# Token attention: probability blocks moved through DRAM instead of sixteen SBUF-to-SBUF moves, and five smaller edits beside it

## The chip, the cores and the metric

One Trainium2 chip, one of its cores. The metric is the device time of the whole kernel in microseconds; the kernel before takes 1877.18 us, the median of three runs (1874.96 to 1879.22).

## What is computed

A two-layer language model tower over 16 sequences of 256 tokens, width 256. Five blocks follow one another, each added to the residual H: token attention with its MLP, rotary attention, a quantised MLP, a recurrent mix, a ternary MLP. The change is in the first block alone, of which this is the core:

```python
x = emb[tokens] + pos_emb[jnp.arange(s)][None, :, :]
x = layer_norm(x, ln1_g, ln1_b)
Q = (x @ Wq + bq).reshape(b, s, N_HEADS, D_HEAD).transpose(0, 2, 1, 3)   # 16 heads of 64; K and V alike
logits = jnp.einsum('bnsd,bntd->bnst', Q, K) / math.sqrt(D_HEAD)
causal = jnp.triu(jnp.full((s, s), NEG, jnp.float32), k=1)
pad_mask = jnp.where(tokens == PAD_TOKEN, NEG, 0.0)
logits = logits + causal[None, None, :, :] + pad_mask[:, None, None, :]
probs = jax.nn.softmax(logits, axis=-1)
attn = jnp.einsum('bnst,bntd->bnsd', probs, V)
attn_out = attn @ Wo + bo
x = x + layer_norm(attn_out, ln2_g, ln2_b)
h = jax.nn.gelu(layer_norm(x, ln3_g, ln3_b) @ W1 + b1, approximate=False)
x = x + (h @ W2 + b2)
```

Everything in this block is float32.

## The kernel before

The token attention runs over 16 batches of 256 tokens. A batch has four steps (`DOUBLES`), u = 0 to 3, and a step handles four heads: two pairs (i) of two heads (h). Steps are numbered s = 4b + u. Batch 0 and batch 15 are written out, the fourteen between them run in a hardware loop of seven turns with two batches each (`batches`). Each engine has its own program; the order on each is written out by hand in its `batch` function, and the engines meet at semaphores. PSUM banks are handed out by the table `ROOMS`; `claim` waits until the bank is free, `settled` and `emptied` wait until it has been read or filled.

In step s TensorE (PE) does, in this order: the scores of step s (L304), in u = 3 also the four transposes of the next batch's x (L270), the V projection (L292), the QK projection for the step that follows (L282), the output projection of the attention of step s - 3 (L346), and PV, which is probabilities times V, for step s - 2 (L335). VectorE (DVE) adds the mask to the scores of step s and takes their minimum (L402), normalises the probabilities of step s - 1 (L416, L420), transposes them in blocks of 32 x 32 into the tile `st` (L431), and brings Q of the next step from PSUM (L410). In u = 3 it also reads the output projection psO of the batch before (L459) ahead of the normalisation, and `out_proj` of u = 0, the next to write psO, waits for that read (`ao_read`). ScalarE (ACT) does the exponentials (L553) and the other PSUM evacuations: xT (L570), V (L582), K (L589), PV (L562).

The block transpose leaves each 32 x 32 block turned, but in the partitions of its queries. PV needs the keys on the partitions, so the blocks have to change partitions: block (g, j) goes from partitions g\*32... of `st` to partitions j\*32... of `pT`. That is what the SP queue's `moves(s)` does, with sixteen DMAs of 64 KB a step (L244), once both halves of step s have been transposed (semaphore `turned`):

```python
for g in range(QB):
    for j in range(QB):
        sp.dma_start(pT[j * 32:(j + 1) * 32, par, :, g, :], st[g * 32:(g + 1) * 32, par, :, j, :]
                     ).then_inc(moved[u], 16)
```

PV of step s waits for all sixteen (`moved[u]`). Steps 62 and 63 take another way: PE transposes them (L318) and ACT brings them into `pT` (L577).

Ahead of the steps, GpSimd (POOL) issues 32 gathers of embedding rows (L698), one after the other, and only then enters its batch program, whose first work is the sum of the embedding and the position for batch 1 (L668). SP loads the weights of the attention in the meantime, then the token rows of batches 1 to 15, broadcast to all partitions (`tokb`, 1.9 MB, lying over `pT`), and the weights of the MLP (`lead`, L838). DVE turns those rows into pad masks for all the batches in a single instruction (L498), and POOL adds the causal mask to them for each batch (`masks`, L634). The loads for the later blocks start when the last batch's residual is done.

The functions that the change touches, with the lines of the profile:

Of the kernel before, what the change touches and what calls it, by code (L numbers as in the profile page):

```python
# [8 lines left out]
F32 = mybir.dt.float32  # L9
# [65 lines left out]
MOVES = QB * QB  # L75
# [41 lines left out]
def token_attention(nc, sem, a, H, ident, mhalf):  # L117

    with ExitStack() as ctx:
# [38 lines left out]
        st = sb("st", [P, 2, NT, QB, 2 * P], F32)  # L158
# [16 lines left out]
        first_loaded, consts, c_chain, pads_loaded, rest_loaded = (s_(n) for n in ("first_loaded", "consts", "c_chain", "pads_loaded", "rest_loaded"))  # L175
# [5 lines left out]
        d_prep, d_tail, pads_ready, p_prep, p_tail = (s_(n) for n in ("d_prep", "d_tail", "pads_ready", "p_prep", "p_tail"))  # L181
        xe_ready, turned = s_("xe_ready"), s_("turned")
        moved = [s_(f"moved{u}") for u in range(DOUBLES)]
        d_passed, p_passed = s_("d_passed"), s_("p_passed")
# [5 lines left out]
                (g2[:, :], row(a["ln2_g"])), (b2[:, :], row(a["ln2_b"])), (bo[:, :], row(a["bo"])),  # L190
                (tokb[:, 1:B, :], row(a["x"][1:B, :]))]
# [18 lines left out]
        def sync(sp, lead):  # L210
# [13 lines left out]
            sp.dma_start(tokb[:, 0, :], row(a["x"][0, :])).then_inc(pads_loaded, 16)  # L224
# [21 lines left out]

            sp.wait_ge(pads_ready, 2)
            for s in range(B * DOUBLES - 2):
                moves(s)

        def tensor(pe, lead):
# [34 lines left out]
            def v_proj(b, u, first):  # L286
# [22 lines left out]
            def p_transposes(s, par, turn, at_step):  # L309

                for i in range(2):
                    need(pe, pn_ready, 2 * s + i + 1)
                    for h in range(HP):
                        out, done = claim("T%d.%d" % (at_step, 2 * i + h), turn)
                        lanes = out[:, :].rearrange("p (c t a) -> p c t a", t=NT, a=32)
                        for t in range(NT):
                            for k in range(NT):
                                m = pe.transpose(lanes[:, k * QB:(k + 1) * QB, t, :],  # L318
                                                 pr[:, par, i, h * NT + t, k * P:(k + 1) * P], ident[:, :])
                        m.then_inc(done, 1)  # L320

            def pv(b, u, turn, at_step, turned_by=None):
# [5 lines left out]
                else:  # L328
                    need(pe, moved[u], 16 * MOVES * (b + 1))
# [22 lines left out]
            def batch(b, par, first, final):  # L352
                for u in range(DOUBLES):
# [7 lines left out]
                    elif not final:  # L361
                        qk_proj(b + 1, 0, b, u, False)
                    else:
                        p_transposes(B * DOUBLES - 2, 0, b, u)
                    if not first or last_step:
# [3 lines left out]
                        out_proj(b if last_step else b - 1, (u - 3) % DOUBLES, turn, step_)  # L369
                    if not first or u > 1:  # L370
# [15 lines left out]
        def vector(dve, lead):  # L386
# [36 lines left out]
            def turn_blocks(b, u):  # L423

                s, par = b * DOUBLES + u, u % 2
                if not isinstance(b, int) or s > 1:
                    inside, v = two_before(b, u)
                    need(dve, moved[v], 16 * MOVES * (inside + 1))
# [49 lines left out]
            def batch(b, par, first, final):  # L478
                for u in range(DOUBLES):
# [16 lines left out]
                    if first and u == 0:  # L496
                        dve.wait_ge(rest_loaded, REST_LOADED)
# [2347 lines left out]
```

## Time and profile before

| | |
|---|---|
| median of three runs | 1877.18 us |
| the profiled execution: its own time | 1876.84 us |
| its span in the trace | 1874.9 us |
| busy: PE, DVE, ACT, POOL | 1679.0, 1368.8, 1144.7, 553.6 us |
| token attention steps in that execution | from about 60 to about 811 us |

The span runs from the first instruction to the last; the 1.9 us between it and the run's own time lie around it. In the views, a line such as `L304 PE MATMUL` names the source line, the engine and the operation; "x16" behind a timeline row is the number of instructions merged into it, and square brackets hold the engine's idle time ahead of the row and what ended it. SPq is the queue of SyncE, which issues DMAs.

### The profile page before, as it was taken

How to read it: one execution, taken by the hardware profiler on the slowest of the kernel's cores; microseconds unless marked ns; L12 is line 12 of the kernel's file. 1: busy time of each engine (PE TensorE's matmuls, PEld its weight loads, DVE VectorE, ACT ScalarE, POOL GpSimd, SP SyncE). 2: the span in 40 equal slices, each digit the busy share in tenths (PEclk: the TensorE clock that was granted, in tenths of full speed). 3: DMA queues.
4: the chain of work that ended last, by engine and by line, in shares of the span. 5: the costliest groups of instructions: out<-in, count | busy, mean ns of one | idle time of the engine just before them, and what ended most of it. 6: DMA issues, size and time to landing. Idle time of an engine off the chain costs nothing. (4 is left out here: it accounts for less than half of the span.)

```text
span 1874.9 us, 35773 instructions
## 1 busy us (share of the span) xinstructions
PE 1679.0 (90%) x10658; PEld 1218.1 (65%) x10658; DVE 1368.8 (73%) x4455; ACT 1144.7 (61%) x3232; POOL 553.6 (30%) x851
## 2 busy tenths in 40 slices
PE   4499999999999999999999799999998667999887
PEld 3377777777777777766666467777775235887444
DVE  2578888888888888735224378888886789899786
ACT  1355555555555555532322288888887777786897
POOL 6312222222222222120000233333331413343454
PEclk9799999999999999999999899999999888999999
DMA  8533333333333333340000000000000000000001
GB/s 245 99 87 91 90 90 90 91 90 90 90 90 90 90 90 90 88 183 8 1 1 1 1 2 1 0 0 0 0 0 1 1 1 1 1 1 1 18 35 40
DMA packets 96579, 93.07 MB, mean 50 GB/s; under 512 B 18896, under 2 KB 93264, under 8 KB 96080
## 3 DMA queue, kind: packets, MB, share of 16 engines
q1 hardware_dynamic: 94928, 87.60, 17.1%
q0 software_dynamic: 1536, 4.20, 1.4%
q8 instruction: 40, 0.66, 0.1%
q14 instruction: 75, 0.61, 0.1%
HBM read 22.52 MB, written 4.19 MB: 14 GB/s over the span
## 5 line engine op out<-in xcount | busy, mean ns | idle before, releaser
L553 ACT ACTIVATE t_pr<-t_sm,t_nmx 128x256 f32<-128x256 f32 x512 | 253.1, 496 | 108.7 <-DVE t_nmx L402 108.7
L402 DVE CUSTOM_DVE_ANT_0 t_sm<-t_ring,t_mask 128x256 f32<-128x256 f32 x512 | 181.6, 420 | 147.4 <-PE t_ring L304 128.9
L282 PE MATMUL t_ring<-t_xT,t_wqk 128*128 128x256 f32 x1024 | 234.8, 383 | 12.5 <-ACT t_xT L570 12.5
L282 PEld LDWEIGHTS t_ring<-t_xT,t_wqk 128*128 128x128 f32 x1024 | 194.8, 191 | 44.7 <-ACT t_xT L570 18.5
L562 ACT ACTIVATE t_at<-t_ring,t_bv 128x256 f32<-128x256 f32 x128 | 53.7, 470 | 204.8 <-PE t_ring L335 204.8
L420 DVE TENSOR_SCALAR t_pr<-t_pr,t_rsu 128x256 f32<-128x256 f32 x512 | 155.5, 376 | 0.0
L304 PE MATMUL t_ring<-t_qk 64*128 64x256 f32 x1024 | 129.5, 393 | 28.1 <-DVE t_qk L410 26.1
L985 ACT ACTIVATE m_hid<-m_psH,m_bias 128x512 f32<-128x512 f32 x64 | 44.0, 687 | 175.5 <-PE m_psH L906 175.5
L335 PE MATMUL t_ring<-t_pT,t_vs 128*64 128x256 f32 x1024 | 124.6, 385 | 26.3 <-DMA t_pT<-t_st 22.8
L431 DVE STREAM_TRANSPOSE t_st<-t_pr 128x1024 f32<-128x1024 f32 x124 | 146.5, 1218 | 0.0
L1733 ACT ACTIVATE r_pr<-r_sm,r_nmx 128x256 f32<-128x256 f32 x256 | 130.2, 509 | 14.2 <-DVE r_nmx L1607 14.2
L304 PEld LDWEIGHTS t_ring<-t_qk 64*128 64x128 f32 x1024 | 95.0, 189 | 61.4 <-DVE t_qk L410 26.5
L292 PE MATMUL t_ring<-t_wv,t_xT 128*128 128x256 f32 x512 | 126.1, 389 | 0.0
L1605 DVE CUSTOM_DVE_ANT_0 r_sm<-r_psS,kr_mask 128x256 f32<-128x256 f32 x256 | 106.7, 417 | 24.2 <-PE r_psS L1453 21.0
L906 PE MATMUL m_psH<-m_xT,m_w 128*128 128x512 f32 x256 | 121.2, 596 | 3.4 <-ACT m_xT L977 3.4
L346 PE MATMUL t_psO<-t_wo,t_at 128*128 128x256 f32 x512 | 121.6, 380 | 0.9 <-ACT t_at L562 0.9
L916 PE MATMUL m_psO<-m_w,m_hid 128*128 128x256 f32 x512 | 121.2, 380 | 0.0
L916 PEld LDWEIGHTS m_psO<-m_w,m_hid 128*128 128x128 f32 x512 | 96.2, 190 | 37.8 <-issue 23.4
L335 PEld LDWEIGHTS t_ring<-t_pT,t_vs 128*64 128x64 f32 x1024 | 70.0, 136 | 76.0 <-issue 50.1
L627 POOL TENSOR_SCALAR t_rs<-t_mv 128x2 f32<-128x2 f32 x32 | 7.9, 248 | 372.0 <-DVE t_mv L468 255.3
L292 PEld LDWEIGHTS t_ring<-t_wv,t_xT 128*128 128x128 f32 x512 | 92.1, 190 | 26.4 <-issue 16.4
L346 PEld LDWEIGHTS t_psO<-t_wo,t_at 128*128 128x128 f32 x512 | 97.4, 191 | 14.7 <-ACT t_at L562 1.5
(315 smaller groups left out, 3924.1 us busy)
## 6 DMA issues: line engine op xcount, KB each, us to landing
t_pT<-t_st SPq DMA_DIRECT2D x992, 64.0 KB, 2.0
out_dram<-b_res SPq DMA_DIRECT2D x16, 256.0 KB, 2.1
m_w<-in_mlp_W_dram SPq DMA_DIRECT2D x2, 1024.0 KB, 24.1
m_braw<-in_ter_w_dram SPq DMA_DIRECT2D x2, 1024.0 KB, 12.2
t_tokb<-in_tok_x_dram SPq DMA_DIRECT2D x1, 1920.0 KB
t_wqk<-in_tok_Wq_dram SPq DMA_DIRECT2D x4, 256.0 KB, 4.2
t_wqk<-in_tok_Wk_dram SPq DMA_DIRECT2D x4, 256.0 KB, 5.2
t_wv<-in_tok_Wv_dram SPq DMA_DIRECT2D x4, 256.0 KB, 5.9
```

The costliest lines, as they stand in the source:

```text
L282: m = pe.matmul(out[:, i * T:(i + 1) * T], wqk[:, u, j, k, i * P:(i + 1) * P], xT[:, k, :], start=(k == 0), stop=(k == KB - 1))
L292: m = pe.matmul(out[:, t * 2 * P:(t + 1) * 2 * P], xT[:, k, t * P:(t + 1) * P], wv[:, u, k, :], start=(k == 0), stop=(k == KB - 1))
L304: m = pe.matmul(outs[h][0][:, t * T:(t + 1) * T], qk[h * DH:(h + 1) * DH, i, 0, t * P:(t + 1) * P], qk[h * DH:(h + 1) * DH, i, 1, :], star ...
L335: m = pe.matmul(out[h * DH:(h + 1) * DH, i * T:(i + 1) * T], vs[:, u, k, c:c + DH], pT[:, u % 2, k, :, c:c + DH].rearrange("p g (t a) -> p ...
L346: m = pe.matmul(psO[:, t * D:(t + 1) * D], at[:, i, t * P:(t + 1) * P], wo[:, 2 * u + i, :], start=(u == 0 and i == 0 and t == 0), stop=(u ...
L402: m = dve.tensor_tensor_reduce(sm[:, i, j, :], ps_in[:, t * T:(t + 1) * T], mask[:, par, t, :], -1.0, UNSET, ALU.add, ALU.min, nmx[:, i, j ...
L420: m = dve.tensor_scalar(pr[:, par, i, j, :], pr[:, par, i, j, :], rsu[:, i, j:j + 1], None, ALU.mult)
L431: dve.transpose(st[:, par, :, :, i * P:(i + 1) * P].rearrange("p k j (h a) -> p h (k j) a", a=32), pr[:, par, i, :, :].rearrange("p h (c a ...
L553: m = nc.scalar.activation(pr[:, par, i, j, :], sm[:, i, j, :], ACT.Exp, bias=nmx[:, i, j:j + 1], scale=-1.0, accum_out=su[:, par, i, j:j ...
L906: m = pe.matmul(psH[:, j % 2, :], w1[:, kb, j * P:(j + 1) * P], xT[:, kb, :], start=(kb == 0), stop=(kb == KB - 1))
L916: m = pe.matmul(psO[:, t, :], hid[:, j % 2, t * P:(t + 1) * P], w2[:, j, :], start=(j == 0 and t % 2 == 0), stop=(j == FB - 1), skip_group ...
L1733: nc.scalar.activation(pr[:, par, h, 0:T], sm[:, par, h, 0:T], ACT.Exp, bias=nmx[:, par, h, 1:2], scale=-1.0, accum_out=su[:, 1, blk, h, f ...
```

## The change

It does the following:

1. `moves(s)`: four stores, one for each group of 32 query partitions, put the whole `st` of the step into an internal DRAM tensor `blocks`; SP waits for the four (`parted[u]`), and one load brings 1 MB back into `pT`, 8 KB to a partition. `moved[u]` now counts one DMA a step. `st` and `pT` have their block and key-half dimensions swapped.
2. Keys are split into even and odd ones instead of first and second half: the block transpose on DVE reads every second element, V's projection reads every second column of xT, and the PE transposes of steps 62 and 63 read and write accordingly.
3. Pad rows come batch by batch: a 128 KB broadcast load for each batch, and POOL (DVE for batch 0) makes the pad mask of one batch at a time. The one load of 1.9 MB and the one large instruction L498 go.
4. The six loads of the MLP's weights leave the start; one each is issued after `moves(s)` of s = 5 to 10.
5. PE order in the last step of a batch: the QK projection for the next batch comes after the output projection instead of before it.

```diff
-        with nc.sbuf_tensor("t_tokb", [P, B, T], I32) as tokb:
-            pass
-        pT = sb("pT", [P, 2, NT, QB, 2 * P], F32)
-        pads = sb("pads", [P, B, T], F32)
+        tokb = sb("tokb", [P, 2, T], I32)
+        pT = sb("pT", [P, 2, QB, NT, 2 * P], F32)
+        pads = sb("pads", [P, T], F32)
...
-        st = sb("st", [P, 2, NT, QB, 2 * P], F32)
+        st = sb("st", [P, 2, QB, NT, 2 * P], F32)
...
+        blocks = nc.dram_tensor("t_blocks", (2, QB, 32, QB, NT * 2 * P), F32, kind="Internal").ap()
...
-            sp.dma_start(tokb[:, 0, :], row(a["x"][0, :])).then_inc(pads_loaded, 16)
+            def token_row(b):
+
+                if b > 1:
+                    sp.wait_ge(pads_ready, b - 1)
+                sp.dma_start(tokb[:, b % 2, :], row(a["x"][b, :])).then_inc(row_loaded[b % 2], 16)
+
+            token_row(0)
...
-            lead()
+            token_row(1)
...
                 for g in range(QB):
-                    for j in range(QB):
-                        sp.dma_start(pT[j * 32:(j + 1) * 32, par, :, g, :], st[g * 32:(g + 1) * 32, par, :, j, :]
-                                     ).then_inc(moved[u], 16)
-
-            sp.wait_ge(pads_ready, 2)
+                    sp.dma_start(blocks[par, :, :, g, :].rearrange("j b c -> b j c"),
+                                 st[g * 32:(g + 1) * 32, par, :, :, :].rearrange("p j k c -> p j (k c)")).then_inc(parted[u], 16)
+                sp.wait_ge(parted[u], 16 * QB * (s // DOUBLES + 1))
+                sp.dma_start(pT[:, par, :, :, :].rearrange("p g k c -> p (g k c)"),
+                             blocks[par].rearrange("j b g c -> (j b) (g c)")).then_inc(moved[u], 16)
+
             for s in range(B * DOUBLES - 2):
                 moves(s)
+                if s % DOUBLES == 0 and 2 <= s // DOUBLES + 2 < B:
+                    token_row(s // DOUBLES + 2)
+                if DOUBLES < s <= DOUBLES + len(lead):
+                    dst, src = lead[s - DOUBLES - 1]
+                    sp.dma_start(dst, src).then_inc(lead_loaded, 16)
...
-                        m = pe.matmul(out[:, t * 2 * P:(t + 1) * 2 * P], xT[:, k, t * P:(t + 1) * P], wv[:, u, k, :],
+                        m = pe.matmul(out[:, t * 2 * P:(t + 1) * 2 * P], xT[:, k, :].rearrange("p (m t) -> p t m", t=NT)[:, t], wv[:, u, k, :],
...
-                                          pT[:, u % 2, k, :, c:c + DH].rearrange("p g (t a) -> p t g a", a=32),
+                                          pT[:, u % 2, :, k, c:c + DH].rearrange("p g (t a) -> p t g a", a=32),
...
                         qk_proj(b, u + 1, b, u, first)
-                    elif not final:
-                        qk_proj(b + 1, 0, b, u, False)
-                    else:
+                    elif final:
                         p_transposes(B * DOUBLES - 2, 0, b, u)
...
                         out_proj(b if last_step else b - 1, (u - 3) % DOUBLES, turn, step_)
+                    if last_step and not final:
+                        qk_proj(b + 1, 0, b, u, False)
...
-                    dve.transpose(st[:, par, :, :, i * P:(i + 1) * P].rearrange("p k j (h a) -> p h (k j) a", a=32),
-                                  pr[:, par, i, :, :].rearrange("p h (c a) -> p h c a", a=32)).then_inc(turned, 1)
+                    dve.transpose(st[:, par, :, :, i * P:(i + 1) * P].rearrange("p j k (h a) -> p h j k a", a=32),
+                                  pr[:, par, i, :, :].rearrange("p h (j b k) -> p (h j) k b", b=32, k=NT)).then_inc(turned, 1)
...
-                    if first and u == 0:
-                        dve.wait_ge(rest_loaded, REST_LOADED)
-                        dve.tensor_scalar(pads[:, 1:B, :], tokb[:, 1:B, :], 0.0, NEG, ALU.is_equal, ALU.mult
-                                          ).then_inc(pads_ready, 1)
...
-            def masks(b, par):
-
+            def masks(b, par, turn):
+
+                need(pool, mask_ready, b)
+                carried(pool, p_passed)
+                need(pool, row_loaded[par], turn)
+                carried(pool, p_passed)
+                pool.tensor_scalar(pads[:, :], tokb[:, par, :], 0.0, NEG, ALU.is_equal, ALU.mult).then_inc(pads_ready, 1)
+                need(pool, pads_ready, b + 1)
+                carried(pool, p_passed)
                 for t in range(NT):
-                    m = pool.tensor_tensor(mask[:, par, t, :], causal[:, t, :], pads[:, bass.ds(b, 1), :], ALU.add)
+                    m = pool.tensor_tensor(mask[:, par, t, :], causal[:, t, :], pads[:, :], ALU.add)
                 m.then_inc(mask_ready, 1)
...
-                    if first:
-                        pool.wait_ge(pads_ready, 2)
-                    masks(b + 1, 1 - par)
+                    masks(b + 1, 1 - par, (b + 1) * 8 + (16 if par else 8))
...
-            def lead():
-                for dst, src in loads:
-                    sp.dma_start(dst, src).then_inc(weights, 16)
-
```

## Rows read from the trace of the kernel before

**Rows 1.** The page's busy line: us, share of the span, instructions.

```profile
PE 1679.0 (90%) x10658; PEld 1218.1 (65%) x10658; DVE 1368.8 (73%) x4455; ACT 1144.7 (61%) x3232; POOL 553.6 (30%) x851
```

**Rows 2.** Waits between 100 and 780 us: total us, times, longest.

```profile
PE t_ring L335 <- DMA t_pT<-t_st: 22.8, 32, 1.6
PE t_ring L282 <- ACT t_xT L570: 10.9, 14, 0.8
PE t_ring L335 <- issue: 0.9, 1, 0.9
```

**Rows 3.** Timeline of PE around one batch: start, us, group, idle ahead.

```profile
477.91 1.95 PE L335 MATMUL t_ring<-t_pT,t_vs 128*64 128x256 f32 x16 [0.90 <-DMA t_pT<-t_st]
...
489.34 1.95 PE L335 MATMUL t_ring<-t_pT,t_vs 128*64 128x256 f32 x16 [0.45 <-DMA t_pT<-t_st]
...
500.33 1.95 PE L335 MATMUL t_ring<-t_pT,t_vs 128*64 128x256 f32 x16
...
507.30 3.69 PE L282 MATMUL t_ring<-t_xT,t_wqk 128*128 128x256 f32 x16 [0.78 <-ACT t_xT L570]
...
512.65 1.95 PE L335 MATMUL t_ring<-t_pT,t_vs 128*64 128x256 f32 x16
...
524.91 1.95 PE L335 MATMUL t_ring<-t_pT,t_vs 128*64 128x256 f32 x16 [1.28 <-DMA t_pT<-t_st]
```

**Rows 4.** Timeline of DVE in the same batch.

```profile
475.15 2.36 DVE L431 STREAM_TRANSPOSE t_st<-t_pr 128x1024 f32<-128x1024 f32 x2
...
486.19 2.37 DVE L431 STREAM_TRANSPOSE t_st<-t_pr 128x1024 f32<-128x1024 f32 x2
...
506.30 0.75 DVE L459 TENSOR_TENSOR t_ao<-t_psO,t_bo 128x256 f32<-128x256 f32 x2
...
510.72 2.37 DVE L431 STREAM_TRANSPOSE t_st<-t_pr 128x1024 f32<-128x1024 f32 x2
513.00 0.83 DVE L410 TENSOR_SCALAR t_qk<-t_ring,t_bq 128x256 f32<-128x256 f32 x2
```

**Rows 5.** SP: its waits, then DMA issues (KB each, median us to landing).

```profile
SPq L244 <- DVE t_st L431: 81.4, 61, 3.2
...
t_pT<-t_st SPq DMA_DIRECT2D x992, 64.0 KB, 2.0
out_dram<-b_res SPq DMA_DIRECT2D x16, 256.0 KB, 2.1
...
kr_cosT<-in_rot_cos_dram SPq DMA_DIRECT2D x1, 512.0 KB, 3.5
```

**Rows 6.** SP's two issuing lines: duration in ns, least, median, most.

```profile
L244 SPq DMA_DIRECT2D t_pT<-t_st x992: 585/597/1462, 66.9 to 791.3; - x199
...
L2435 SPq DMA_DIRECT2D out_dram<-b_res x16: 372/372/393, 1763.2 to 1871.2; - x16
```

**Rows 7.** Windows: busy of each engine, granted clock, DMA share, GB/s.

```profile
400.00:500.00 100.00, 95.06 (x551) 74.33 (x549) 81.38 (x291) 55.76 (x189) 24.34 (x34) 1.00 0.35 91
...
829.00:831.00 2.00, 2.00 (x13) 1.79 (x12) 2.00 (x5) 0.21 (x1) 0.64 (x1) 1.00 0.99 415
```

**Rows 8.** Timeline of the start, and PE's first wait for blocks.

```profile
32.70 2.16 DVE L498 TENSOR_SCALAR t_pads<-t_tokb 128x3840 f32<-128x3840 int32 x1 [0.30 <-DMA t_tokb<-in_tok_x_dram]
...
32.97 2.70 POOL L698 DMA_INDIRECT H<-in_tok_emb_dram,t_index  x1 [0.30 <-issue]
35.98 0.95 POOL L698 DMA_INDIRECT H<-in_tok_emb_dram,t_index  x1 [0.30 <-issue]
...
58.25 0.75 DVE L438 BATCH_NORM_STATS2 t_st<-t_xe 128x6 f32<-128x256 f32 x2 [23.39 <-POOL t_xe L668]
...
78.77 1.95 PE L335 MATMUL t_ring<-t_pT,t_vs 128*64 128x256 f32 x16 [2.07 <-issue]
```

**Rows 9.** Groups by line from 100 to 780 us: busy, mean ns.

```profile
L292 PEld LDWEIGHTS t_ring<-t_wv,t_xT 128*128 128x128 f32 x464 | 83.4, 190 | 23.6 <-issue 14.6
```

**Rows 10.** Timeline of POOL: the step ahead of x1, with its idle time.

```profile
490.03 1.42 POOL L640 TENSOR_TENSOR t_x<-t_xe,t_g 128x256 f32<-128x256 f32 x2 [8.11 <-DVE t_xe L450]
```

More of the change, by code:

```diff
@@ L174, in token_attention @@
         tok_loaded, indexed, i_chain, gathered0, gathered1, gathered = (s_(n) for n in ("tok_loaded", "indexed", "i_chain", "gathered0", "gathered1", "gathered"))
-        first_loaded, consts, c_chain, pads_loaded, rest_loaded = (s_(n) for n in ("first_loaded", "consts", "c_chain", "pads_loaded", "rest_loaded"))
+        first_loaded, consts, c_chain, rest_loaded = (s_(n) for n in ("first_loaded", "consts", "c_chain", "rest_loaded"))
         qk_loaded = [s_(f"qk_loaded{u}") for u in range(DOUBLES)]
@@ L181, in token_attention @@
         d_prep, d_tail, pads_ready, p_prep, p_tail = (s_(n) for n in ("d_prep", "d_tail", "pads_ready", "p_prep", "p_tail"))
+        row_loaded = [s_(f"row_loaded{i}") for i in range(2)]
         xe_ready, turned = s_("xe_ready"), s_("turned")
         moved = [s_(f"moved{u}") for u in range(DOUBLES)]
+        parted = [s_(f"parted{u}") for u in range(DOUBLES)]
+        blocks = nc.dram_tensor("t_blocks", (2, QB, 32, QB, NT * 2 * P), F32, kind="Internal").ap()
         d_passed, p_passed = s_("d_passed"), s_("p_passed")
@@ L189, in token_attention @@
         rest = [(bv[:, :], a["bv"]), (wo[:, :, :], a["Wo"].rearrange("(m p) n -> p m n", p=P)),
-                (g2[:, :], row(a["ln2_g"])), (b2[:, :], row(a["ln2_b"])), (bo[:, :], row(a["bo"])),
-                (tokb[:, 1:B, :], row(a["x"][1:B, :]))]
+                (g2[:, :], row(a["ln2_g"])), (b2[:, :], row(a["ln2_b"])), (bo[:, :], row(a["bo"]))]
         FIRST_LOADED, REST_LOADED = 16 * len(first_loads), 16 * len(rest)
@@ L208, in two_before, with sync @@
             return (b, u - 2) if u > 1 else (b - 1, u + DOUBLES - 2)
-        def sync(sp, lead):
+        def sync(sp, lead, lead_loaded):
             def qk_weights(u):
@@ L314, in p_transposes @@
                         out, done = claim("T%d.%d" % (at_step, 2 * i + h), turn)
-                        lanes = out[:, :].rearrange("p (c t a) -> p c t a", t=NT, a=32)
+                        lanes = out[:, :].rearrange("p (g k t a) -> p k t g a", k=NT, t=NT, a=32)
                         for t in range(NT):
                             for k in range(NT):
-                                m = pe.transpose(lanes[:, k * QB:(k + 1) * QB, t, :],
-                                                 pr[:, par, i, h * NT + t, k * P:(k + 1) * P], ident[:, :])
+                                keys = pr[:, par, i, h * NT + t, :].rearrange("p (m k) -> p k m", k=NT)
+                                m = pe.transpose(lanes[:, k, t], keys[:, k], ident[:, :])
                         m.then_inc(done, 1)
@@ L328, in pv @@
                 else:
-                    need(pe, moved[u], 16 * MOVES * (b + 1))
+                    need(pe, moved[u], 16 * (b + 1))
                 out, done = claim("PV%d" % at_step, turn)
@@ L427, in turn_blocks @@
                     inside, v = two_before(b, u)
-                    need(dve, moved[v], 16 * MOVES * (inside + 1))
+                    need(dve, moved[v], 16 * (inside + 1))
                 for i in range(2):
                     dve.wait_ge(pn_ready, 2 * s + i + 1)
-                    dve.transpose(st[:, par, :, :, i * P:(i + 1) * P].rearrange("p k j (h a) -> p h (k j) a", a=32),
-                                  pr[:, par, i, :, :].rearrange("p h (c a) -> p h c a", a=32)).then_inc(turned, 1)
+                    dve.transpose(st[:, par, :, :, i * P:(i + 1) * P].rearrange("p j k (h a) -> p h j k a", a=32),
+                                  pr[:, par, i, :, :].rearrange("p h (j b k) -> p (h j) k b", b=32, k=NT)).then_inc(turned, 1)
             def prep_stats(b):
@@ L516, in vector @@
             dve.tensor_copy(index[:, :], tokf[:, :]).then_inc(indexed, 1)
-            dve.wait_ge(pads_loaded, 16)
-            dve.tensor_scalar(pads[:, 0, :], tokb[:, 0, :], 0.0, NEG, ALU.is_equal, ALU.mult).then_inc(pads_ready, 1)
+            dve.wait_ge(row_loaded[0], 16)
+            dve.tensor_scalar(pads[:, :], tokb[:, 0, :], 0.0, NEG, ALU.is_equal, ALU.mult).then_inc(pads_ready, 1)
             dve.wait_ge(pads_ready, 1)
@@ L521, in vector @@
             for t in range(NT):
[L522 removed]
+                m = dve.tensor_tensor(mask[:, 0, t, :], causal[:, t, :], pads[:, :], ALU.add)
             m.then_inc(mask_ready, 1)
@@ L846, in main @@
                 sp.wait_ge(late_loaded, LATE)
-            return lead, main
+            return main
         def gpsimd(pool):
@@ L1178, in vector @@
             return lead, main
-        return dict(sync=sync, tensor=tensor, vector=vector, scalar=scalar, gpsimd=gpsimd)
+        return dict(loads=loads, weights=weights, sync=sync, tensor=tensor, vector=vector, scalar=scalar, gpsimd=gpsimd)
 def token_phases(nc, sem, a, mlp, H, ahead, ctx, rotary):
@@ L1195, in _ @@
             def _(sp):
-                lead, main = ffn["sync"](sp)
-                att["sync"](sp, lead)
+                main = ffn["sync"](sp)
+                att["sync"](sp, ffn["loads"], ffn["weights"])
                 main()
```

4 lines of the change are left out of this document (1 added, 3 removed).

## The prediction

> **What bounds the kernel now.** I read the busy line first [rows 1]: PE is busy for 90% of the span, and all that the change touches lies in the attention steps. There the waits say what PE lacks [rows 2]: of 680 us it waited 22.8 + 0.9 us ahead of PV for the moved blocks (58 steps, so 14.5 batches) and 10.9 us ahead of the QK projection for xT, and for nothing else. So PE sets the pace, and these two waits, with the start, are all that can be won without making its work shorter. The timeline of one batch shows where they fall [rows 3]: from PV of u = 0 at 477.91 to the next at 524.91 are 47.0 us, 11.75 a step; PV waits 0.90 or 1.28 in u = 0 and 0.45 in u = 1, and the QK projection 0.78 in u = 3.
>
> Why are the blocks late? SP issues sixteen DMAs a step of 597 ns each [rows 6] and waits for DVE only 81.4 / 61 = 1.33 us a step [rows 5]. (11.75 - 1.33) / 16 = 0.65 us is thus the distance between two issues, and the trip from the end of the block transposes to the last landing is L = 0.1 + 15 x 0.65 + 2.0 (landing, rows 5) = 11.85 us. SP is almost full, and the trip is almost all issuing.
>
> How long may the trip be? I take the end of the transposes from [rows 4] and PV's start without its wait from [rows 3].
> - Transposed in u = 3: 510.72 + 2.37 = 513.09; PV 524.91 - 1.28 = 523.63. Budget 10.54.
> - Transposed in u = 0: 477.51; PV 488.89, which includes the 0.90 waited at 477.91. Budget 10.48.
> - Transposed in u = 1: 488.56; PV 500.33 - 0.45. Budget 11.32.
> - Transposed in u = 2: PE's step is longer here (500.33 to 512.65 is 12.32, against 10.99 from 489.34), so 12.65.
>
> A wait in u = 0 also gives the next step more time, so a batch waits W = (L - 10.54) + (L - 11.32), each term nothing when negative. For L = 11.85 that is 1.84; measured were 23.7 / 14.5 = 1.63. The model fits the rows and I use it below.
>
> **The moves.** Removed: 15 x 0.65 us of issuing. Added: a trip in two legs.
>
> First leg, four stores. Issuing: no row shows a store from 32 partitions; the nearest are 372 ns (a 256 KB store) and 597 ns (a block move) [rows 6], so three distances of 0.4 to 0.65. Landing of a 256 KB store: 2.1 us [rows 5]. If issuing limits, the leg is 0.1 + 3 x 0.4 + 2.1 = 3.4 us. If data does: the block moves reach 91 GB/s at a DMA share of 0.35 and the late weight loads 415 at 0.99 [rows 7], so 256 to 420 GB/s for full engines and 4.1 or 2.5 us for 1 MB; with some 1.8 us around the data (2.0 less the little that a 64 KB move needs) the leg is 4.4 to 6.0. The runs here are 2 KB, between the two, so I take 3.3 + 1.8 + 0.1 = 5.2.
>
> Second leg, the load of 1 MB after SP's wait: 512 KB landed after 3.5 us [rows 5]; another 512 KB at 415 GB/s are 1.3. With 0.1 for the wait, 4.9.
>
> L = 5.2 + 4.9 = 10.1 us; from below 3.4 + 4.9 = 8.3, from above 6.0 + 4.9 = 10.9. At 10.1 no step of the loop waits: the 22.8 + 0.9 go. The first PV, at 78.77, waited 2.07 [rows 8], so its budget is 11.85 - 2.07 = 9.8, and 0.3 of the wait is left. Gain 23.7 + 1.8 = 25.5 us. If data sets L = 10.9, W = 0.36 a batch, and 6 us come back. What hides the trip is PE's own work between transposes and PV; beyond 10.5 us each microsecond shows.
>
> SP now waits inside `moves` for its stores. Behind that wait stand only the load and later moves, and with about 5 us from its start to the load's issue out of 11 it isn't the bound. DVE waits for `moved` two steps back before it overwrites `st`; that was PV's condition one step earlier, so it adds nothing.
>
> The Trainium skill has a rule that speaks against this ("SBUF — State Buffer", Door 1: The DMA port swizzle): 32 partitions reach only eight of the sixteen DMA ports, some 218 GB/s at best. By an estimate from that page the stores' data would take 4.8 us, L would be about 11.6, W 1.3 and the time some 20 us longer than in my sum. No row shows a DMA from 32 partitions that is limited by its data, so the trace neither bears it out nor speaks against it.
>
> **Even and odd keys.** Nothing is added in count. DVE's transposes (2.37 us for two, rows 4) read with a step of 8 bytes, and so do the weight loads of the V projection, 190 ns each [rows 9] under matmuls that start 0.23 us apart (sixteen in 3.69 us, rows 3). No row here has such a step. From below: no cost, as the number of elements is the same. From above: twice the time. For the transposes that is +2.4 us a step, for the weight loads 2 x 0.19 - 0.23 = +0.15 each, 1.2 a step. I take nothing, since 1024 elements in 1.18 us are slow beside the same engine's 3840 in 2.16 [rows 8], so reading is not what limits it. The Trainium skill says ("SBUF — State Buffer", Door 1, the note on 16-byte cachelines) that an access pattern is free while two hits fall on a line, which a step of 8 bytes in float32 still meets; by it also the sum gets nothing.
>
> **PE's order in u = 3.** The QK projection waited 0.78 for ACT's xT [rows 3]. The output projection comes first now, but `ao_read` holds it: DVE reads psO from 506.30 to 507.05 [rows 4], the V projection ended at 507.30 - 0.78 = 506.52. It starts at about 507.19 instead of 507.30. So 0.11 is won, not 0.78: 14 x 0.11 = 1.5 us, bounds 0 and 10.9. Q and K for the next scores come 1.8 us later, ahead of PV, which ran from 512.65 for 1.95; K's evacuation fits under it, Q's comes after DVE's transposes anyhow, at 513.00 [rows 4].
>
> **Pad rows.** DVE's large instruction ran at 32.70 for 2.16 us; the gather beside it took 2.70 instead of 0.95 [rows 8]. All 32 gathers stand in a row ahead of POOL's sum for batch 1, on which DVE waited 23.39 us and everything behind it. So 1.75 us go from the path: bounds 0 and 2.2. The new POOL instruction in each batch (as the 0.71 us of its neighbours, or twice that) comes ahead of x1, where POOL waited 8.11 us [rows 10]: hidden. The row loads of 128 KB are small.
>
> **MLP weights.** They leave a start that waits for gathers, not for DMA bandwidth: no gain. In steps 5 to 10 two of them are 1 MB, 2.5 to 4.1 us of the engines behind the step's load. The second may delay the next step's stores by 1 us against slack of 0.4. Cost 1 us, bounds 0 and 3.
>
> **Sum.** 1876.84 - 25.5 - 1.5 - 1.75 + 1 = 1849.1. That execution lies 0.3 us under the median, so I say 1849.
>
> **Rivals.**
> 1. *The trip fits only in part.* The stores' data run below the block moves' 256 GB/s, or land late, and L is 10.5 to 11.9: W up to 1.9. For it: the margin is only 0.4 us, and no row shows the DRAM round trip. Time 1850 to 1876; at L = 11.6, 14.5 x 1.34 + 1.5 = 21 us over my sum, 1870. The port rule of the Trainium skill ("SBUF — State Buffer", Door 1) would end here.
> 2. *The trip is longer than the old one.* At each PV PE waits for the load. It decides from L = 11.9, just over the old trip, where the other 2 us of gains are used up. At L = 13, W = 4.1 against the 1.84 that the same model gives for before: 14.5 x 2.3 = +33, less those 2, 1908. Against it: a store of 256 KB landed in 2.1 us and loads reached 415 GB/s.
> 3. *The 8-byte step costs.* Doubled transposes would use up DVE's slack: Q is evacuated after them, by 513.00 + 0.83 = 513.83 in u = 3 and 489.4 in u = 1, and the scores start when PV ends, at about 514.5 and 490.8 [rows 3, 4]. Of 2.4 us 1.7 come up in u = 3 and 1 in each other step: 4.7 x 15 = 70 less the 28 gained, 1919. Doubled weight loads: 63 x 1.2 = 75 of PE time, alike.
> 4. *The change does little at DMA:* something else holds PV as soon as the blocks are early (Q is evacuated by 489.4, the scores come at 490.8, a margin of 1.4): 1865 to 1877.
> 5. *More is won:* the new order hides all of xT's wait: 1839.
>
> **Chances.** My forecast 0.56 (1844 to 1853 by itself), rival 1 0.17, rival 2 0.08, rival 3 0.11, rival 4 0.04, rival 5 0.04. The range 1838 to 1880 leaves out rivals 2 and 3, 0.19. What a measurement can tell from no change is about 0.2%, 3.8 us. Faster: 0.56 + 0.15 + 0.03 + 0.04 = 0.78. Within 0.2%: 0.03. Slower: 0.19.
>
> **What would show it.** Right: PE's waits ahead of PV from 100 to 780 us under 2 us, a batch in 45.2 us, four stores and a load per step on SP, the load landing under 10.5 us after the transposes; the gather of 2.70 us gone and POOL's sum at about 55.2; a wait of about 0.65 ahead of the output projection in u = 3, ended by DVE. Wrong: waits for `pT` in every u = 0, a transpose over 1.3 us, weight loads of V over 200 ns, or waits of the scores on Q.

## The result

The changed kernel takes 1856.32 us, the median of four runs (1855.42 to 1857.73), against 1876.71 us before. The ratio is 0.9892, with a 95% interval of 0.9878 to 0.9906: 20.4 us faster, where 28 were forecast. The direction, the range and most of the terms held; one term, the length of the trip through DRAM, was too short by 0.9 us up to the start of PV, and that alone is more than the difference.

The profiled execution took 1855.42 us with a span of 1853.6. Its busy line, answering [rows 1], shows the same work in less time:

```profile
PE 1677.3 (90%) x10658; PEld 1220.3 (66%) x10658; DVE 1367.5 (74%) x4454; ACT 1145.6 (62%) x3232; POOL 568.5 (31%) x866
```

The waits of PE between 100 and 765 us (total, times, longest), answering [rows 2]. The wait ahead of PV has shrunk from 23.7 to 9.1 us, but has not gone; the one ahead of the QK projection is replaced by one ahead of the output projection, which DVE ends:

```profile
PE t_psO L358 <- DVE t_ao L471: 9.2, 14, 0.7
PE t_ring L347 <- DMA t_pT<-t_blocks: 8.9, 22, 1.1
...
PE t_ring L347 <- issue: 0.2, 1, 0.2
```

The timeline of PE over one batch, answering [rows 3]. From PV of u = 1 at 339.23 to the next at 384.99 are 45.8 us instead of 47.0. These two still wait, 0.37 and 0.58 us, and PV of u = 0 at 373.43 doesn't; the output projection in u = 3 waits 0.66 and the QK projection behind it nothing:

```profile
339.23 1.95 PE L347 MATMUL t_ring<-t_pT,t_vs 128*64 128x256 f32 x16 [0.37 <-DMA t_pT<-t_blocks]
...
357.00 1.96 PE L358 MATMUL t_psO<-t_wo,t_at 128*128 128x256 f32 x8 [0.66 <-DVE t_ao L471]
358.80 3.62 PE L294 MATMUL t_ring<-t_xT,t_wqk 128*128 128x256 f32 x16
...
373.43 1.95 PE L347 MATMUL t_ring<-t_pT,t_vs 128*64 128x256 f32 x16
...
384.99 1.95 PE L347 MATMUL t_ring<-t_pT,t_vs 128*64 128x256 f32 x16 [0.58 <-DMA t_pT<-t_blocks]
```

DVE's transposes and its read of psO in that batch, answering [rows 4]:

```profile
347.51 2.37 DVE L443 STREAM_TRANSPOSE t_st<-t_pr 128x1024 f32<-128x1024 f32 x2
...
356.11 0.75 DVE L471 TENSOR_TENSOR t_ao<-t_psO,t_bo 128x256 f32<-128x256 f32 x2
...
360.25 2.36 DVE L443 STREAM_TRANSPOSE t_st<-t_pr 128x1024 f32<-128x1024 f32 x2
```

SP's queue beside them: four stores, a pause, one load. The transposes end at 347.51 + 2.37 = 349.88, and the load is issued at 355.82. So the first leg takes 5.94 us. Below it stands how the DMAs land, answering [rows 5]: the load after 4.8 us.

```profile
349.91 2.70 SPq L249 DMA_DIRECT2D t_blocks<-t_st  x4
355.82 0.34 SPq L252 DMA_DIRECT2D t_pT<-t_blocks  x1
```

```profile
t_blocks<-t_st SPq DMA_DIRECT2D x248, 256.0 KB, 4.1
t_pT<-t_blocks SPq DMA_DIRECT2D x62, 1024.0 KB, 4.8
```

Where the time of the stores goes is seen in windows (answering [rows 7]; the last three numbers are granted clock, DMA share and GB/s). The window at 347 holds a load. The last one spans nearly all the data of the four stores, 1 MB in 4.8 us, and the four before it are single microseconds within it. Both kinds keep the DMA engines busy, but the stores move half as much in the same time:

```profile
347.00:348.00 1.00, 1.00 (x6) 0.87 (x6) 1.00 (x4) 0.83 (x3) 0.00 (x0) 1.00 1.03 434
...
351.38:352.38 1.00, 1.00 (x12) 0.52 (x10) 0.00 (x0) 0.24 (x1) 0.00 (x0) 1.00 1.01 213
352.38:353.38 1.00, 1.00 (x12) 0.91 (x10) 0.04 (x1) 0.60 (x2) 0.00 (x0) 1.00 0.92 184
353.38:354.38 1.00, 1.00 (x10) 0.65 (x9) 1.00 (x5) 0.16 (x1) 0.00 (x0) 1.00 1.00 303
354.38:355.38 1.00, 1.00 (x8) 0.92 (x6) 1.00 (x7) 1.00 (x5) 0.00 (x0) 1.00 0.77 209
...
350.70:355.50 4.80, 4.80 (x39) 3.58 (x36) 2.15 (x13) 2.12 (x7) 0.00 (x0) 1.00 0.90 219
```

The start, answering [rows 8]. No gather takes over 0.95 us any more, POOL's sum for batch 1 begins at 54.97 instead of 56.95, the scores behind it at 66.20 instead of 67.64, and the first PV waits 0.97 instead of 2.07:

```profile
54.97 1.27 POOL L683 TENSOR_TENSOR t_xe<-H,t_pos 128x512 f32<-128x512 f32 x1
...
66.20 3.78 PE L316 MATMUL t_ring<-t_qk 64*128 64x256 f32 x16 [25.23 <-DVE t_qk L422]
...
76.43 1.95 PE L347 MATMUL t_ring<-t_pT,t_vs 128*64 128x256 f32 x16 [0.97 <-issue]
```

The balance up to the first up-projection of the MLP (811.10 us before, 792.49 after: 18.6 us): PE's idle time ahead of PV over the whole kernel fell from 26.3 to 10.6, which is 15.7; that ahead of the two projections fell from 12.5 + 0.9 to 0.8 + 10.2, which is 2.4, of which 0.5 come back because their matmuls are busy that much longer; the start gave 1.4; PE's transposes of the last two steps take 0.7 back (0.4 for what they now read and write, the rest for the granted clock, see the last section). That makes 18.3. Behind that point the two profiled executions differ by 2.7 us. The change has nothing there, and the same stretch takes 1060.8 to 1064.0 us in the profiled executions of the experiments, so I don't count it. What is left between these 18.3 us of two executions and the 20.4 of the medians has no row.

### The profile page after: what moved, and what is told of

Its sections match the earlier page's. It is cut to its first block and busy times, and to the rows that moved or that the text cites. A ratio compares the mean times of both kernels' runs of the same rounds, so it can differ in the third digit from the quotient of the medians.

```text
span 1853.6 us, 35163 instructions
## 1 busy us (share of the span) xinstructions
PE 1677.3 (90%) x10658; PEld 1220.3 (66%) x10658; DVE 1367.5 (74%) x4454; ACT 1145.6 (62%) x3232; POOL 568.5 (31%) x866
## 5 line engine op out<-in xcount | busy, mean ns | idle before, releaser
L316 PEld LDWEIGHTS t_ring<-t_qk 64*128 64x128 f32 x1024 | 95.0, 189 | 60.5 <-issue 26.3
L347 PE MATMUL t_ring<-t_pT,t_vs 128*64 128x256 f32 x1024 | 124.6, 385 | 10.6 <-DMA t_pT<-t_blocks 8.9
L358 PE MATMUL t_psO<-t_wo,t_at 128*128 128x256 f32 x512 | 123.5, 384 | 10.2 <-DVE t_ao L471 9.2
L915 PE MATMUL m_psH<-m_xT,m_w 128*128 128x512 f32 x256 | 121.2, 596 | 3.4 <-ACT m_xT L986 3.4
L925 PE MATMUL m_psO<-m_w,m_hid 128*128 128x256 f32 x512 | 121.2, 380 | 0.0
```

The source lines that it names most:

```text
L316: m = pe.matmul(outs[h][0][:, t * T:(t + 1) * T], qk[h * DH:(h + 1) * DH, i, 0, t * P:(t + 1) * P], qk[h * DH:(h + 1) * DH, i, 1, :], star ...
L358: m = pe.matmul(psO[:, t * D:(t + 1) * D], at[:, i, t * P:(t + 1) * P], wo[:, 2 * u + i, :], start=(u == 0 and i == 0 and t == 0), stop=(u ...
L915: m = pe.matmul(psH[:, j % 2, :], w1[:, kb, j * P:(j + 1) * P], xT[:, kb, :], start=(kb == 0), stop=(kb == KB - 1))
L925: m = pe.matmul(psO[:, t, :], hid[:, j % 2, t * P:(t + 1) * P], w2[:, j, :], start=(j == 0 and t % 2 == 0), stop=(j == FB - 1), skip_group ...
```

## The experiments

Throughout, "trip" is the time from the end of a step's second block transpose to the start of its PV, in those steps in which PV waited for the blocks; the figures are medians over these steps, each worked out from the timelines of DVE and PE. As it is seen only where PV waited, in the last two rows it is that of the five and the two slowest steps. "Landed" is the time from the same end to the landing of the step's last load (or move), the median over all the steps from 4 to 59; PV starts 0.1 to 0.2 us behind a landing for which it waited. "Waits ahead of PV" are PE's, from 100 to 765 us (before: 100 to 780). Times are medians; ratios are to the kernel before, run on the same chip. The edits are shown in part: the counts of the semaphores that go with them are left out.

| kernel | trip, us | landed, us | waits ahead of PV, us | time, us | ratio (95% interval) |
|---|---|---|---|---|---|
| before | 11.8 | 11.62 | 23.7 | 1876.71 | |
| changed | 11.0 | 10.78 | 9.1 | 1856.32 | 0.9892 (0.9878 to 0.9906) |
| old moves | 11.7 | 11.46 | 22.2 | 1870.12 | 0.9967 (0.9954 to 0.9979) |
| a fifth store | 11.7 | 11.43 | 20.3 | 1868.91 | 0.9961 (0.9947 to 0.9975) |
| store order 0, 2, 1, 3 | 10.6 | 10.36 | 4.9 | 1851.89 | 0.9870 (0.9853 to 0.9886) |
| load by group | 10.5 | 10.32 | 3.7 | 1851.55 | 0.9874 (0.9854 to 0.9895) |
| old PE order | 11.0 | 10.75 | 9.0 | 1858.34 | 0.9905 (0.9888 to 0.9921) |
| weights at the start | 11.0 | 10.77 | 9.3 | 1856.35 | 0.9889 (0.9872 to 0.9905) |
| early read of psO | 11.0 | 10.75 | 14.3 | 1852.46 | 0.9870 (0.9853 to 0.9886) |
| order + early read | 10.6 | 10.37 | 10.1 | 1847.75 | 0.9849 (0.9833 to 0.9866) |
| group + early read | 10.7 | 10.42 | 8.8 | 1847.87 | 0.9848 (0.9831 to 0.9864) |
| order + group + early read | 11.0 | 9.65 | 3.0 | 1840.38 | 0.9814 (0.9797 to 0.9830) |
| the same, late statistics | 11.8 | 9.69 | 3.0 (and 13.9 for V) | 1866.00 | 0.9942 (0.9926 to 0.9959) |

**Old moves.** Everything new except part 1.

```diff
                 for g in range(QB):
-                    sp.dma_start(blocks[par, :, :, g, :].rearrange("j b c -> b j c"), ...).then_inc(parted[u], 16)
-                sp.wait_ge(parted[u], 16 * QB * (s // DOUBLES + 1))
-                sp.dma_start(pT[:, par, :, :, :].rearrange("p g k c -> p (g k c)"), ...).then_inc(moved[u], 16)
+                    for j in range(QB):
+                        sp.dma_start(pT[j * 32:(j + 1) * 32, par, g, :, :], st[g * 32:(g + 1) * 32, par, j, :, :]
+                                     ).then_inc(moved[u], 16)
```

> The changed kernel with part 1 undone: sixteen SBUF-to-SBUF moves a step, everything else new (keys, order, pad rows, weights). Theory: the moves through DRAM brought the 15 us that PE no longer waits ahead of PV, so this run gives them back: waits for pT of 1.6 to 2.0 us a batch, 1872 to 1874 us. Rival: the other four parts brought most of the gain; then this run stays near 1860 to 1865.

Measured 1870.12 us. Its waits:

```profile
PE t_ring L344 <- DMA t_pT<-t_st: 21.4, 29, 2.1
PE t_psO L355 <- DVE t_ao L468: 9.3, 14, 0.7
...
PE t_ring L344 <- issue: 0.8, 1, 0.8
```

The waits came back, 1.5 us a batch. The moves through DRAM bring 13.8 us of the 20.4, the other four parts together 6.6. That is 2 to 4 us more than the theory left them. The interval of this run reaches up to 1872.8 us, the near end of the theory only, and its profiled execution, the slowest of six at 1873.39, is just 3.4 us ahead of the kernel before at the MLP. So what the four parts bring together is known to a few microseconds only; that the moves bring most of the gain is clear of that.

**A fifth store.** One suspected cost more, to see whether PV follows the trip.

```diff
+                sp.dma_start(spare[par], st[0:32, par, :, :, :].rearrange("p j k c -> p j (k c)")).then_inc(parted[u], 16)
-                sp.wait_ge(parted[u], 16 * QB * (s // DOUBLES + 1))
+                sp.wait_ge(parted[u], 16 * (QB + 1) * (s // DOUBLES + 1))
```

> The changed kernel with a fifth store of 256 KB a step (a copy of the first group into a spare tensor that nobody reads). It makes the first leg longer by about 1.1 to 1.3 us, the trip about 12.1. Theory (PV waits as the trip passes its budgets of 10.5 and 11.3): W rises by 2 x 1.2 a batch less what is under the second budget, some 1.6 us, 14.5 batches, +23 us: 1877 to 1882, about the old time. Rival: there is slack in the trip, or PE's waits come from somewhere else; then it stays within 1856 to 1862.

Measured 1868.91 us, half of the slowdown that I expected, but the trip also grew by only 0.7 us instead of 1.2. With budgets of 10.54 and 11.32 a trip of 11.67 gives W = 1.13 + 0.35 = 1.48 a batch; measured were 20.3 / 14.5 = 1.40:

```profile
PE t_ring L349 <- DMA t_pT<-t_blocks: 18.7, 24, 1.5
...
PE t_ring L349 <- issue: 1.6, 3, 0.8
```

So the model of the budgets stands, and what I had wrong was the price of this store. It isn't one of the four over again: it writes whole rows of 8 KB, they write 2 KB pieces.

**Store order 0, 2, 1, 3.** The same four stores, neighbours in the queue taken from partitions below and above 64.

```diff
-                for g in range(QB):
+                for g in (0, 2, 1, 3):
                     sp.dma_start(blocks[par, :, :, g, :].rearrange("j b c -> b j c"),
```

> The changed kernel with the four stores issued in the order of groups 0, 2, 1, 3, so that neighbours in the queue read partitions under and over 64. Theory of the ports (32 partitions reach half of the SBUF ports): two stores in flight use all ports, the first leg falls from 6.0 to about 5 us and with it half of PE's waits, 1850 us. Rival: the rate is set by each DMA engine working through its own 2 KB pieces, one store after another; no change, 1856 us.

Measured 1851.89 us, 4.4 us under the changed kernel by the medians. The intervals of the two ratios just overlap, so what settles it is the trace. The transposes end at 348.04 here (345.68 + 2.36), so the first leg has fallen to 5.52 us. The windows below lie as far behind the end of the transposes as those of the changed kernel above: 211, 344, 266 and 90 GB/s stand against 213, 184, 303 and 209, and the stores' megabyte is through in 4.05 us instead of 4.8:

```profile
348.07 2.44 SPq L249 DMA_DIRECT2D t_blocks<-t_st  x4
353.56 0.34 SPq L252 DMA_DIRECT2D t_pT<-t_blocks  x1
```

```profile
349.54:350.54 1.00, 1.00 (x12) 0.52 (x10) 0.00 (x0) 0.23 (x1) 0.00 (x0) 1.00 0.96 211
350.54:351.54 1.00, 1.00 (x12) 0.91 (x10) 0.02 (x1) 0.61 (x2) 0.00 (x0) 1.00 1.02 344
351.54:352.54 1.00, 1.00 (x11) 0.65 (x9) 1.00 (x5) 0.15 (x1) 0.00 (x0) 1.00 0.80 266
352.54:353.54 1.00, 1.00 (x8) 0.92 (x6) 1.00 (x7) 1.00 (x5) 0.00 (x0) 1.00 0.24 90
...
348.88:352.93 4.05, 4.05 (x36) 2.89 (x33) 1.41 (x9) 1.38 (x5) 0.00 (x0) 1.00 0.90 259
```

Pieces, bytes and queue are the same in both runs. That rules out the rival, a rate set by each engine's own 2 KB pieces. One difference was not tried apart from the partitions: groups 0 and 1 write pieces that lie side by side in `blocks`, groups 0 and 2 don't. Against the DRAM side as the cause speaks the order 0, 1, 2, 3 itself. All its neighbours lie side by side in `blocks`, and yet its rate rises, to 303 GB/s, in the one window in which the second store gives way to the third and the partitions change sides (the second landed at 353.94). The partitions fit both runs; they are the likely cause.

**Load by group.** The load cut into four, each behind its own store.

```diff
+                for g in range(QB):
+                    sp.wait_ge(parted[g], 16 * (s + 1))
+                    sp.dma_start(pT[:, par, g, :, :].rearrange("p k c -> p (k c)"),
+                                 blocks[par, :, :, g, :].rearrange("j b c -> (j b) c")).then_inc(moved[u], 16)
```

> The changed kernel, but the load of a step is cut into four by query group, and each waits for its own store only. Theory: the trip of 10.9 us is two legs in sequence, 6.0 of stores and 4.8 of load; overlapped it falls to about 8.7 to 9.3, under every budget, and PE's waits ahead of PV (9 to 10.6 us) vanish: 1846 to 1848 us. Rival: the DMA engines are full in both legs, so the loads only queue up behind the stores and the trip stays over 10.5: 1853 to 1857.

Measured 1851.55 us, between the two. The trip fell to 10.5, not to 9: the four loads follow close behind the stores, but the engines work through the same 2 MB, and each of the loads needs nearly as long to land as the whole one did. Their pieces are 2 KB instead of 8: behind the last store, from 354 to 356 us, they move 251 GB/s, where the whole load moved 434. Whether the pieces or the four waits cost this was not told apart.

```profile
347.29 2.71 SPq L249 DMA_DIRECT2D t_blocks<-t_st  x4
350.04 3.55 SPq L253 DMA_DIRECT2D t_pT<-t_blocks  x4
```

```profile
t_blocks<-t_st SPq DMA_DIRECT2D x248, 256.0 KB, 4.2
t_pT<-t_blocks SPq DMA_DIRECT2D x248, 256.0 KB, 4.3
```

**Old PE order.** Part 5 undone.

```diff
-                    elif final:
+                    elif not final:
+                        qk_proj(b + 1, 0, b, u, False)
+                    else:
                         p_transposes(B * DOUBLES - 2, 0, b, u)
...
-                    if last_step and not final:
-                        qk_proj(b + 1, 0, b, u, False)
```

> The changed kernel with part 5 undone: in the last step of a batch the QK projection for the next batch again comes before the output projection. Theory (the output projection waits for DVE's read of psO almost as long as the QK projection waited for xT, 0.66 against 0.78): +1.5 to +2 us, 1858 us. Rival: the order is worth the whole 0.78 a batch, 1867 us.

Measured 1858.34 us, 2.0 more. The intervals of the two kernels overlap, so the time alone shows nothing, but the waits agree: 0.78 us a batch ahead of the QK projection instead of 0.66 ahead of the output projection.

```profile
PE t_ring L294 <- ACT t_xT L578: 10.9, 14, 0.8
PE t_ring L347 <- DMA t_pT<-t_blocks: 8.7, 20, 1.4
```

**Weights at the start.** Part 4 undone.

```diff
             token_row(1)
+            for dst, src in lead:
+                sp.dma_start(dst, src).then_inc(lead_loaded, 16)
...
-                if DOUBLES < s <= DOUBLES + len(lead):
-                    dst, src = lead[s - DOUBLES - 1]
-                    sp.dma_start(dst, src).then_inc(lead_loaded, 16)
```

> The changed kernel with part 4 undone: the six loads of the MLP's weights again issued at the start. Theory: their place in steps 5 to 10 costs about 1 us (one wait of 1.15 us for pT at 156.24), and the start waits for the gathers, not for bandwidth: 1855 us, one long wait less in the trace. Rival: at the start they delay something on the path, slower by 1 us or more.

Measured 1856.35 us, the same as the changed kernel. The long wait that I had put down to the 1 MB loads has a fellow here too: the first PV in u = 1 that waits has a trip of 12.2 us. Neither placing costs anything that can be measured.

**Early read of psO.** The other wait of PE, taken away by moving DVE's read.

```diff
                     masked(b, u, par, 0)
+                    if last_step and not first:
+                        tail_read(b - 1)
                     masked(b, u, par, 1)
```

> The changed kernel, with DVE's read of psO moved ahead of the second half of the mask additions in the last step of a batch. It takes the wait of 0.66 us ahead of the output projection away. Theory: the block transposes of that step come no earlier while PE comes 0.66 earlier, so the budget of the trip shrinks from 10.5 to 9.9 and the wait turns up ahead of PV of u = 0 instead: 1854 to 1857, no change. Rival: the wait simply goes, 14 x 0.66 = 9 us, 1847.

Measured 1852.46 us, 3.9 less, between theory and rival. The wait of 9.2 us is gone; 5.2 of it turn up ahead of PV and 3.3 ahead of the scores:

```profile
PE t_ring L347 <- DMA t_pT<-t_blocks: 12.7, 20, 1.4
PE t_ring L316 <- DVE t_qk L422: 2.4, 7, 0.4
PE t_ring L347 <- issue: 1.6, 4, 0.7
PE t_ring L316 <- issue: 0.9, 5, 0.2
```

The sum of the waits hardly moves, as the theory says. That 3.9 us are won all the same comes in part from the eight matmuls behind the removed wait: the output projection is busy 121.2 us instead of 123.5. For the rest I have no row.

**Combinations.** These have no edit of their own: load by group with early read, store order with early read, and all three, the loads then in the order 0, 2, 1, 3 as well.

> Both together: loads by query group and the early read of psO. Theory: with a trip of about 9 us the shrunken budget of 9.9 still holds, so the 0.66 us a batch are now won too: 9 us under the run with loads by group alone, 1837 to 1839. Rival: DVE or Q's evacuation, which follows the transposes at 0.7 us before the scores, becomes the bound: 1843 to 1847.

> Store order 0, 2, 1, 3 with one load, and the early read of psO. Trip 10.5, budget of u = 0 now 9.9 and of u = 1 10.5: waits ahead of PV of 0.6 us a batch, some 9 us in all, where the store order alone had 5.7; of the 9.2 us that the read frees 4 to 5 remain: 1847 to 1848 us. Rival: nothing remains, 1852.

> Store order 0, 2, 1, 3, loads by query group in the same order, and the early read of psO. Theory: the two ways to shorten the trip add up, it falls from 10.5 with either to about 10.0, just over the shrunken budget of 9.9 in u = 0 and under all others: waits ahead of PV under 3 us, 1842 to 1844 us. Rival: both save the same time, the data of the stores; the trip stays 10.4 and the time that of early read with loads by group, 1847 to 1848.

The first missed: 1847.87 us, since the trip of 10.7 does not fit the budget of 9.9. The second gave 1847.75, as expected. All three together gave 1840.38 us, a little better than the theory, and 0.8% under the changed kernel. The last load lands after 9.65 us, under the budget of 9.9, and in all but five steps PV doesn't wait:

```profile
PE t_ring L348 <- DMA t_pT<-t_blocks: 3.0, 5, 1.1
PE t_ring L317 <- DVE t_qk L423: 2.1, 6, 0.4
...
PE t_ring L317 <- issue: 1.0, 6, 0.2
```

The rival, that both edits save the same time, falls: the landing came down from 10.4 with either to 9.65 with both. The pair of these two without the early read was not run.

**Late statistics.** On top of these, `tail_stats` goes behind the transposes and Q's evacuation.

```diff
-                    if last_step and not first:
-                        tail_stats(b - 1)
...
                     if last_step and not first:
+                        tail_stats(b - 1)
                         tail_norm(b - 1)
```

> As the run with all three, and DVE's statistics of the output projection moved behind the block transposes and Q's evacuation of u = 3. Theory: the transposes of u = 3 end about 1.1 us earlier, so the budget for PV of u = 0 is 11 us again and Q is ready well before the scores; against it stands DVE's wait of about 1.3 us for POOL ahead of the last normalisation, in a step where DVE had 1.4 us idle. 1839 to 1842 us. Rival: that wait delays the masks of the next step and with them everything, 1848 to 1855.

Measured 1866.00 us: the rival was right, and too mild. DVE's wait for POOL appears as foreseen, but DVE then starts the next masks late, ACT's exponentials and its evacuation of V follow, and PE waits for V and for Q:

```profile
DVE t_ao L490 <- POOL t_rs L643: 17.7, 14, 1.3
PE t_ring L348 <- ACT t_vs L596: 13.9, 6, 2.4
PE t_ring L317 <- DVE t_qk L423: 13.9, 13, 1.3
```

**Pad masks in pieces.** On the kernel before: L498 cut into fifteen.

```diff
-                        dve.tensor_scalar(pads[:, 1:B, :], tokb[:, 1:B, :], 0.0, NEG, ALU.is_equal, ALU.mult
-                                          ).then_inc(pads_ready, 1)
+                        for row_ in range(1, B):
+                            m = dve.tensor_scalar(pads[:, row_, :], tokb[:, row_, :], 0.0, NEG, ALU.is_equal, ALU.mult)
+                        m.then_inc(pads_ready, 1)
```

> The kernel before, with DVE's one pad-mask instruction of 3840 elements (2.16 us) cut into fifteen of 256. Theory: that single instruction kept GpSimd from issuing a gather (2.70 us instead of 0.95); fifteen short ones leave gaps, so the gather takes under 2 us and the sum for batch 1 starts up to 1.75 us earlier than 56.95. Rival: the gather was held up by the full DMA queues of that moment; it stays at 2.70 us.

One run took 1878.16 us, which tells nothing at this size; the timeline does. The two gathers beside the fifteen pieces take 1.03 us each, none takes 2.70, and POOL's sum starts at 55.33:

```profile
34.22 1.03 POOL L699 DMA_INDIRECT H<-in_tok_emb_dram,t_index  x1 [0.30 <-issue]
...
55.33 1.27 POOL L669 TENSOR_TENSOR t_xe<-H,t_pos 128x512 f32<-128x512 f32 x1
```

The loads in flight are those of the kernel before. So the one long DVE instruction held up the gather, not the DMA queues.

## Why the prediction was right, and where it was off

- **PE's waits set what can be won.** Right. 15.7 of the 18.6 us up to the MLP are idle time of PE ahead of PV.
- **The old trip, 11.85 us, is almost all issuing.** Right: 11.8 is read off the steps that waited, and sixteen moves in the new kernel give 11.7 again. The prediction calls this the time to the last landing. That is 11.6; 0.2 us more pass before PV starts, and the new sum of 10.1 has no term for them.
- **The budgets of 10.54 and 11.32 and W as their excess.** Right for long trips: 1.48 against 1.53 measured for the old moves (11.67), 1.48 against 1.40 with the fifth store (11.67). For short trips the model says too little: 0.43 against 0.63 for the changed kernel (10.97), 0.06 against 0.34 with the other store order (10.60). It takes one trip for all steps, and they vary. Here the step transposed in u = 0, with its budget of 10.48, waits most often (13 times in 15 batches), which I had covered by the wait of u = 0 that then hardly exists.
- **The first leg, 5.2 us.** This is the term that failed. "The runs here are 2 KB, between the two, so I take 3.3" us for 1 MB of data. The leg took 5.94 us, close to my upper end of 6.0. The data alone took 4.8 us, at 219 GB/s with the engines 0.90 busy, under even the 256 that I had taken as the slow end from moves of 1 KB pieces. The piece's size was the wrong row to go by; the order of the stores, and with it most likely the partitions of neighbouring ones, mattered. A second error hid a part of this one: 1.1 us lay around the data, not 1.9, so the leg was short by 0.7 us and not by 1.5. The second leg was right (4.9 forecast; the load landed after 4.8).
- **"At 10.1 no step of the loop waits".** With L = 11.0 instead of 10.1, 10.6 us of waits ahead of PV are left instead of 0.3. Two of the signs of being wrong came with them: the load lands after 10.8 us, not under 10.5, and PV waits for `pT` in u = 0, in 9 of 15 batches. That is the miss of 7 us, and more: part 4 gave 1 us back that I had charged. The case was written down as the upper bound of the leg (L = 10.9, 6 us back, 1855) and as the near end of rival 1. The margin of 0.4 us under a budget, with no row for the round trip, deserved more than 0.17.
- **The ports' rule** of the Trainium skill ("SBUF — State Buffer", Door 1: The DMA port swizzle) would have given 11.6 us for the trip and 1870 us. Its price for the stores' data, 4.8 us at 218 GB/s, is what the trace shows, 4.8 us at 219. What made that estimate too long is the same 1.9 us around the data, of which 1.1 came. The rate isn't even, though: 184 to 213 GB/s while the first two stores run, 303 where the second meets the third. The Trainium skill also says ("SBUF — State Buffer", "Can I just issue two DMAs to hit both halves?") that two transfers in different halves serialise. Here it came out otherwise: with the halves alternating one microsecond reached 344 GB/s, and the trip was 0.4 us shorter.
- **PE's order: 0.11 a batch, 1.5 us.** Right: 0.78 became 0.66. Undoing it costs 2.0 us by the medians, which the intervals don't confirm.
- **Pad rows: 1.75 us.** Right in its place and its cause; 1.98 at POOL, 1.4 at the scores. The difference is DVE's normalisation at 60.38, which took 2.73 us instead of 2.19: POOL's masks, later by the new instruction of 1.10 us ahead of them, now run beside it.
- **MLP weights: 1 us.** Not seen.
- **Even and odd keys: nothing.** Right for what runs in every step: the median transpose takes 1222 ns against 1217, V's weight load 196 against 190, still under its matmul. Not quite for PE's transposes of steps 62 and 63, which I didn't price: at the full clock the second sixteen of them take 2.19 us instead of 1.97, some 0.4 us over all 32 by an estimate from that.
- **Rivals 2, 3 and 4** fell: the trip is shorter than the old one, the 8-byte step costs nothing on the path, and PV starts as soon as the blocks are there. Rival 5 fell too; the new order alone hides 0.12 of the 0.78 us a batch.

What stays open is the variation of the trip from step to step, the rest of the 3.9 us of the early read, and some 2 us of the gain that no row shows.

## What to carry to other kernels

Where a chain of transfers is hidden behind another engine's work, work out its budget for each place in the loop, and compare it with the chain's upper bound, not its middle: here 0.9 us a trip decided 10 us. Before calling a transfer bound by its size, look at which partitions its neighbours in the queue touch, and try another order; reordering four stores cost nothing and cut their leg by 0.4 us. When two waits sit on one engine, shorten both together: alone each of the three edits brought 4 to 5 us, and together 16.

## What was not expected of the hardware

- Four stores of 256 KB from 32 partitions each moved their megabyte in 4.8 us, at 219 GB/s with the DMA engines 0.90 busy; a 1 MB load to 128 partitions reached 434 GB/s at 1.03. With the stores' halves alternating it was 4.05 us, and 344 GB/s in the fastest microsecond.
- PE's transposes of the probabilities in steps 62 and 63, which now read every second float32 and write to other places in PSUM, have longer weight loads: 209 ns instead of 140 at the full granted clock, under matmuls of 283 instead of 272, and sixteen of them take 2.19 us instead of 1.97. V's weight loads with the same step stayed at 196 against 190. Which of the two, the reading or the writing, makes them slower was not tried.
- Most of what their medians over all 32 show (401 ns a matmul instead of 273) is the clock. The granted clock went to the lower level, 1.2 GHz, from about 770 to 777 us here and from 791 to 795 before; PE had stood idle for 3.4 us just ahead of it in both kernels. At that level a matmul takes 417 ns here and 418 before, a weight load 226 in both. With group + early read the clock didn't fall there, and the 32 matmuls took 4.5 us instead of 5.9. Below, the second sixteen at the full clock, here (L331) and before (L318), then the first sixteen here at the lower level:

```profile
L331 PEld LDWEIGHTS t_ring<-k_ident,t_pr x16: 195/209/218, 783.9 to 785.7; 128*128 128x128 f32 x16
L331 PE MATMUL t_ring<-k_ident,t_pr x16: 281/283/385, 783.9 to 785.8; 128*128 128x128 f32 x16
...
L318 PEld LDWEIGHTS t_ring<-k_ident,t_pr x16: 139/140/143, 802.8 to 804.3; 128*128 128x128 f32 x16
L318 PE MATMUL t_ring<-k_ident,t_pr x16: 272/272/329, 802.8 to 804.4; 128*128 128x128 f32 x16
...
L331 PE MATMUL t_ring<-k_ident,t_pr x16: 417/417/487, 770.7 to 773.9; 128*128 128x128 f32 x16
```

- One DVE instruction of 2.16 us held up a gather's issue on GpSimd by 1.75 us (2.70 instead of 0.95 us); cut into fifteen, it cost the two gathers beside it 0.08 us each, though the pieces took 3.38 us in sum.
